# Transposes of batch 0 ahead of the bias products, with a semaphore of their own for the query's constants

### What does this kernel compute?

```python
def _L0_attn_ref(x, w_q, b_q, w_k, b_k, w_v, b_v, w_out, b_out):
    q = jnp.einsum('bsd,ed->bse', x, w_q) + b_q
    k = jnp.einsum('bsd,ed->bse', x, w_k) + b_k
    v = jnp.einsum('bsd,ed->bse', x, w_v) + b_v
    scores = jnp.einsum('bqd,bkd->bqk', q, k) * scaling      # scaling = 1/sqrt(128)
    attn = jax.nn.softmax(scores, axis=-1)
    out = jnp.einsum('bqk,bkd->bqd', attn, v)
    return jnp.einsum('bsd,ed->bse', out, w_out) + b_out

x = _layernorm(x + _L0_attn_ref(x, ...), axis=-1)
x = _layernorm(x + _L0_ffn_ref(x, ...), axis=-1)   # router Wr, br; experts W1, g1, be1, gelu, W2
```

### What was edited?

TensorE's program has the transposes of batch 0 (`project(0, 0)` and `(0, 1)`) between the product w_q^T w_k and the bias products. b_q, b_k and wr_sb signal a semaphore `query_consts_in` and are issued ahead of b_v; b_v, b_out and b_r still signal `consts_in`. VectorE waits for the first three before it makes `bq_cols`, and makes `bv_cols` after the first maximum, behind a wait for the other three. A further semaphore `warm_ready` is declared and not used.

```diff
@@ semaphores @@
+        query_consts_in, warm_ready = sem("query_consts_in"), sem("warm_ready")
@@ SyncE @@
             sp.dma_start(x_tok[0][:], x_v[0]).then_inc(x_in[0], 16)
-            for dst, b in ((bq, b_q), (bk, b_k), (bv, b_v)):
-                sp.dma_start(dst[:], b.rearrange("(d a) -> d a", a=1)).then_inc(consts_in, 16)
-            sp.dma_start(wr_sb[:], w_r).then_inc(consts_in, 16)
+            for dst, b in ((bq, b_q), (bk, b_k)):
+                sp.dma_start(dst[:], b.rearrange("(d a) -> d a", a=1)).then_inc(query_consts_in, 16)
+            sp.dma_start(wr_sb[:], w_r).then_inc(query_consts_in, 16)
+            sp.dma_start(bv[:], b_v.rearrange("(d a) -> d a", a=1)).then_inc(consts_in, 16)
             sp.dma_start(bout_bc[:], b_out.rearrange("(a d) -> a d", a=1).to_broadcast([P, D])).then_inc(consts_in, 16)
             sp.dma_start(br_bc[:], b_r.rearrange("(a d) -> a d", a=1).to_broadcast([P, E])).then_inc(consts_in, 16)
@@ TensorE @@
-            def products_setup():
-                pe.wait_ge(weights_in, 32)
-                pe.matmul(work[:, 0:D], w_rows[0][:], w_rows[1][:], start=True, stop=True).then_inc(setup_pe, 1)
+            def products_setup(step):
+                if step == 0:
+                    pe.wait_ge(weights_in, 32)
+                    pe.matmul(work[:, 0:D], w_rows[0][:], w_rows[1][:], start=True, stop=True).then_inc(setup_pe, 1)
+                    return
                 pe.wait_ge(setup_dve, 1)
                 pe.matmul(value_sum[:, 0:1], w_rows[1][:], bq[:], start=True, stop=True)
...
-            products_setup()
+            products_setup(0)
             pe.wait_ge(ident_ready, 1)
-            for i in range(PROJECTIONS):
-                if i == 4:
-                    pe.wait_ge(setup_dve, 3)
-                project(0, i)
+            project(0, 0)
+            project(0, 1)
+            products_setup(1)
+            project(0, 2)
+            project(0, 3)
+            pe.wait_ge(setup_dve, 3)
+            project(0, 4)
             pe.wait_ge(proj_taken, 4)
             score(0)
@@ VectorE @@
-            dve.wait_ge(consts_in, 96)
-            then(dve.tensor_scalar(bv_cols[:], ones[:], bv[:, 0:1], None, ALU.mult))
+            dve.wait_ge(query_consts_in, 48)
             dve.tensor_scalar(bq_cols[:], ones[:], bq[:, 0:1], None, ALU.mult).then_inc(setup_dve, 1)
...
             project(0, 4)
             maximum(0)
-
+            dve.wait_ge(consts_in, 48)
+            then(dve.tensor_scalar(bv_cols[:], ones[:], bv[:, 0:1], None, ALU.mult))
             then(dve.tensor_scalar(before[:], column[:], partition[:, 0:1], None, ALU.is_gt))
```

### What does the profiler show before the change?

How to read it: one execution, slowest core, us unless ns; L and a number is a source line. 1 busy time by engine, 2 the same in 40 slices (tenths; PEclk the granted TensorE clock), 3 DMA queues, 4 the chain that set the end, 5 groups by cost and what they waited for, 6 DMA issues and landing times.

```text
span 619.3 us, 12382 instructions
## 1 busy us (share of the span) xinstructions
PE 503.4 (81%) x2976; PEld 393.4 (64%) x2976; DVE 450.4 (73%) x2249; ACT 361.7 (58%) x868; POOL 337.2 (54%) x369
## 2 busy tenths in 40 slices
PE   4889999999999999999984159979988178988630
PEld 3667777777777777768763047767766167766520
DVE  2669788988889888898888336767775178777870
ACT  2456887766667665676652016666766066787740
POOL 0010215745557455575666751777777326767775
PEclk9999999999999999999998567989999678888755
DMA  6800001000010000110001464555332144555210
GB/s 174 257 1 3 1 1 37 32 23 23 32 35 32 23 22 32 36 36 23 28 32 37 123 146 102 157 145 132 100 100 60 35 122 138 141 139 152 80 42 1
DMA packets 54678, 43.84 MB, mean 71 GB/s; under 512 B 10826, under 2 KB 48410, under 8 KB 54609
## 3 DMA queue, kind: packets, MB, share of 16 engines
q1 hardware_dynamic: 45392, 25.98, 16.0%
q0 software_dynamic: 9216, 17.07, 8.4%
HBM read 22.73 MB, written 22.35 MB: 73 GB/s over the span
## 4 chain that ended last, share of the span: by engine, by line
PE 51%; DVE 17%; issue 10%; POOL 7%; ACT 5%; DMA 5%; SPq 3%; ACTq 1%; POOLq 0%; DVEq 0%
PE value_sum L566 9%; PE turned L546 8%; PE scores L468 4%; PE scores L470 4%; PE scores L469 4%; POOL out_dram L455 4%; POOL partial_rows L455 3%; DMA partial_rows<-row_out,row_in 3%; PE work L575 3%; PE scores L693 3%; DVE raw_max L963 2%; PE value_sum L468 2%; PE value_sum L693 2%; PE value_sum L470 2%; PE value_sum L469 2%
## 5 line engine op out<-in xcount | busy, mean ns | idle before, releaser
L419 POOL DMA_INDIRECT routed_rows<-x,place x128 | 124.5, 973 | 62.1 <-issue 34.4
L455 POOL DMA_INDIRECT out_dram<-row_out,row_in x80 | 78.8, 984 | 48.3 <-ACT row_out L874 24.3
L455 POOL DMA_INDIRECT partial_rows<-row_out,row_in x80 | 78.8, 985 | 41.5 <-issue 21.9
L755 ACT ACTIVATE probs<-scores,minus_max 128x1024 f32<-128x1024 f32 x64 | 71.6, 1120 | 32.6 <-DVE minus_max L965 32.0
L963 DVE TENSOR_REDUCE raw_max<-scores 128x1 f32<-128x1024 f32 x64 | 78.0, 1220 | 13.5 <-PE scores L470 13.3
L854 ACT ACTIVATE normed<-scores,row_rstd 128x128 f32<-128x128 f32 x160 | 45.7, 369 | 62.4 <-DVE row_rstd L1263 60.3
L1274 DVE BATCH_NORM_STATS2 row_stats<-scores 128x6 f32<-128x128 f32 x160 | 44.6, 292 | 46.0 <-PE scores L693 46.0
L766 ACT COPY pT<-turned 128x512 f32<-128x512 f32 x64 | 37.4, 585 | 69.5 <-PE turned L546 69.0
L864 ACT ACTIVATE actT<-turned,g_cols 128x128 f32<-128x128 f32 x160 | 60.5, 465 | 17.7 <-PE turned L707 17.3
L546 PE MATMUL turned<-ident,probs 128*128 128x128 f32 x512 | 66.6, 273 | 2.5 <-ACT probs L755 2.5
L546 PEld LDWEIGHTS turned<-ident,probs 128*128 128x128 f32 x512 | 59.2, 141 | 12.6 <-ACT probs L755 5.5
(11 more groups left out here) (225 smaller groups left out, 1177.6 us busy)
## 6 DMA issues: line engine op xcount, KB each, us to landing
row_in<-routed_rows SPq DMA_DIRECT2D x160, 66.0 KB
partial_in<-partial_rows SPq DMA_DIRECT2D x80, 64.0 KB
x_tok<-in_L_attn_x_dram SPq DMA_DIRECT2D x8, 512.0 KB, 4.4
routed_rows<-pad_row SPq DMA_DIRECT2D x32, 66.0 KB, 1.9
routed_rows<-x,place POOLq DMA_INDIRECT x128, 2.3
partial_rows<-row_out,row_in POOLq DMA_INDIRECT x80
out_dram<-row_out,row_in POOLq DMA_INDIRECT x80
partial_rows<-pad_row SPq DMA_DIRECT2D x16, 64.0 KB
```

Of the source, the lines that this page charges most:

```text
L419: pool.indirect_dma_start(routed[s], bass.IndirectOffsetOnAxis(ap=place[rows_buffer(C)][:, t, s:s + 1], axis=0), x1[rows_buffer(C)][:, t, ...
L455: pool.indirect_dma_start(target, bass.IndirectOffsetOnAxis(ap=index, axis=0), row_out[g % OUT_BUFFERS][:, t, :], None, bounds_check=size ...
L755: act.activation(probs[s % 2][:], scores[s % 2][:].rearrange("p a b -> p (a b)"), ACT.Exp, bias=minus_max[:, s % 2:s % 2 + 1], accum_out=t ...
```

### What were the times without the change?

| what | value |
|---|---|
| time, median of 3 runs | 619.68 us (618.05 to 620.3) |
| the profiled execution | 621.07 us, span 619.3 us |
| busy share of the span | PE 81%, DVE 73%, ACT 58%, POOL 54% |
| first 5 us / 5 to 10 us / 10 to 15 us: PE busy | 0.79 / 1.22 / 4.45 us |
| issued by SyncE at | w_q 0.73, w_k 1.18, x of batch 0 1.64, b_q 2.12, b_k 2.60, b_v 3.07, wr_sb 3.54, b_out 4.02, b_r 4.49 us |
| bv_cols on VectorE (L904) | 8.24 us, 0.29 us long, after 6.17 us of idle time |

### What did the forecast say?

The prediction took the chain of waits through TensorE's early wait for six small transfers to bound the kernel: 619.7 - 3.7 = 616.0 us, with a small allowance for TensorE's clock 616.3 us, range 614.4 to 619.0 us.

### What happened to the run time?

Run time stayed within half a per cent, down by 0.44%.

| | before | after |
|---|---|---|
| median of 15 runs | 619.68 us (617.16 to 620.53) | 616.28 us (614.72 to 619.86) |
| ratio, with 95% interval | | 0.9956 (0.9941 to 0.9971) |
| profiled execution, span | 619.3 us | 613.9 us |
| first projection starts | 13.00 us | 8.74 us |
| `base_i`, the last step of VectorE before the expert part, starts | 343.02 us | 338.63 us |

A forecast was written before the change was run, and what follows sets the result against it.

The forecast's parts named there:

- The wait lies on the path to the end: First 13 us: TensorE's wait for six small transfers is on the chain that sets the end; 3.7 us carried through.
- Start of the transposes and arrival of the constants: Batch 0: transposes start when x lands at 5.44 us; the query's last constant lands by 5.6 to 6.0 us.
- Length of the pieces up to the first projection: TensorE, batch 0: transposes 1.95 us, products 1.73 us; first projection at about 9.3 in place of 13.00 us.
- `bv_cols` behind the first maximum: VectorE, batch 0: the multiplication making bv_cols, 0.29 us, moves behind the first maximum, where there was a little room.
- TensorE's clock: Batch 0: if the rise near 24.5 us doesn't move forward with the work, 1 to 2 us come back.
- Sum: Whole kernel: 619.7 - 3.7 = 616.0 us, with a small share allowed for the clock: 616.3 us.
- a share for the clock: Small part of the 1 to 2 us lost if TensorE's rise stays put, allowed for in the 616.3 us.
- The other side: TensorE rises much later; 7 us of its pieces between 25 and 40 us take twice as long: 623 us.

### Why the prediction held, and where its terms were off

**The cause.** The changed kernel is faster because the first projection of batch 0 (the product of the transposed x with w_q^T w_k, on TensorE) starts at 8.74 in place of 13.00 us, and nearly all behind it moves along. Before, TensorE waited until 8.78 us, for `bq_cols`, which VectorE could make only when the last of six small transfers had landed at 8.21 us; then came four bias products and eight transposes. Of the six, the products read only b_q, b_k and wr_sb, and the transposes none. Now the transposes start when x is there, at 5.44 us, and the products come behind them, at 7.17 us, when the three constants that they need have landed and `bq_cols` has been ready since 6.14 us. Each half of the change alone gave a lead of 2.50 us (the order: 617.76 us against 619.45) or of 2.67 us (the semaphore: 617.43), both together 4.26 us. With the lead taken away again by seven memsets ahead of the identity matrix, which the transposes need, the kernel took 620.72 us against 619.45, with the first projection at 13.77 us; so nothing else in the change helps or hurts by more than about 1 us.

**The wait lies on the path to the end: right.** With the start held back by nineteen memsets, the first projection came 15.07 us later than before and the kernel took 15.7 us longer (14.2 to 17.2, from four runs). Start and end move one for one, as far as this interval can tell.

**Start of the transposes and arrival of the constants: right.** 5.44 us was forecast and measured for the transposes. The last constant needed, wr_sb, was expected between 5.6 and 6.0 us; `bq_cols` ran from 5.85 us. How long these small transfers take has little to do with their size: b_q, b_k and b_v have 0.5 KB each and took 2.4 to 3.2 us, wr_sb with 8 KB took 2.8. The Trainium skill, in "DMA: Bandwidth & Descriptors", section "Anatomy of one DMA — SWDGE (gpsimd) path", puts a fixed cost of about 2.0 us on every transfer of GpSimd's path. The small ones here are issued by SyncE, by another path, and took 0.4 to 1.2 us more than that; no run here times such a transfer on GpSimd's path.

**Length of the pieces up to the first projection: too long.** The prediction added the busy time of the transposes, 1.95 us, to the distance of the products, 1.73 us, and rounded up, to 9.3 us: 3.86 us behind 5.44. It was 3.30 us: 1.73 us from the first transpose to the first product and 1.57 us from there to the projection. Busy time counts the tail of the last matmul, beneath which the next already runs: that is 0.22 us. The products were 0.16 us shorter because they no longer stand behind a wait: the second began 0.45 us behind the first before, and 0.29 us after. The rounding is the rest. So the lead was 4.26 and not 3.7 us.

**`bv_cols` behind the first maximum, where VectorE was said to have a little room: without cost, though the room was not there.** VectorE worked without a pause from the first maximum of the softmax to the second. The second began 11.76 us behind the first projection, in place of 11.58 before, but the transposes that wait for its softmax came 14.62 us behind it, in place of 14.75.

**TensorE's clock: the main point right, a part missed.** The prediction allowed for a rise that stays where it was while the work moves forward. The rise moved with the work: before, matmuls of 512 columns are 0.43 us apart (1.2 GHz) until 24.3 us, 11.3 us behind the first projection; after, until 19.6 us, 10.8 us behind it; with the late start more than 10.8 us behind it. (The records show a granted clock of 1.00 through these first slow stretches; there the level has to be read from the distance of the matmuls.) What it missed is that the clock can fall again in batch 0: in two of the seven traces without filled gaps it did, granted clock 0.77 and 0.89 in the stretches from 25 and from 30 us of one, 0.95 and 0.70 in the other, and took back 1.6 and 1.5 us of the lead. Both traces had an early rise, 8.7 us behind the first projection, behind it a wait of 1.39 or 1.43 us for the softmax, where the other five had 0.25 to 0.46 us, and an idle time of 1.61 us on TensorE about 1 us ahead of the fall. This last gap stands in all seven traces, so it alone doesn't bring the fall. With six matmuls whose results nobody reads in each of the two gaps of 1.61 us, in a trace with a rise 9.1 us behind the first projection and a wait of 1.27 us for the softmax, the clock didn't fall; that is one trace. The Trainium skill states in "TensorE: Matmul & The Clock Gate", section "Part 1: The HAM clock gate", that the monitor's window is free-running and isn't reset when a kernel starts, so that the point of transition varies from run to run. The traces agree that it varies: two of the same kernel rose at 17.4 and near 19.7 us, with their first projections at 8.71 and 8.74 us. These 2.3 us are more than the 500 ns to either side that the same section names. That the phase of the window decides whether the clock falls later is a guess and not shown.

**Sum: 616.3 us forecast, 616.28 us measured, in part by luck.** The forecast was a gain of 3.4 us: a lead of 3.7 us, less a share for the clock. The lead was 0.6 us larger, and the gain came out smaller than the lead: 2.7 us (1.8 to 3.7) in the first comparison, against 4.26 us at the first projection. The medians alone differ by 3.40 us, as forecast, while the ratio of all the runs says 2.7. Of the two outcomes that were held most likely it was the second: within 0.5% (chance 0.44), and not faster by over 0.5% (0.50). A second comparison of the same two kernels gave 4.8 us (3.4 to 6.1), so the lead lies between the two. The falls of the clock are one source of such scatter. The part of the kernel behind the attention, with the experts, is another: from `base_i`, VectorE's last step before it, to the end of the span it took between 274.3 and 277.6 us over eight traces of kernels that are the same there. A lasting loss of 1 us behind the lead is neither shown nor quite excluded: the lead of 4.26 us alone would give 0.9931, outside the first interval (0.9941 to 0.9971) and inside the second (0.9901 to 0.9945). For each of the two halves of the change, and for the changed kernel with its start held back by two different amounts, the shift of the first projection alone gives a ratio within the measured interval. For the changed kernel with the filler matmuls it doesn't: it was 7.4 us (5.5 to 9.3) faster than the kernel before, with a lead of 4.3 to 4.4 us, and the cause of the rest is open.

**The other side, 623 us by a clock that stays low up to 40 us: didn't come.** The clock rose in every trace before 40.73 us, also with the late start, and the falls that were seen lasted about 4 us and cost 1.5 to 1.6 us each.

### What carries over to other kernels?

Look at the first idle time of the busiest engine and ask which transfer of a shared semaphore ended it, and whether the work behind it reads that transfer; give the early readers a semaphore of their own, and put work whose inputs come first ahead of it in the engine's order. Add the pieces of a pipelined engine from start to start, not by busy time. A gain of half a per cent is near the scatter of runs: compare marks inside the traces (here the first projection and the last step before the expert part), and let a larger artificial delay measure how much of a shift arrives.

### What did the hardware show that was not expected?

TensorE's clock fell while it was still working most of the time (3.54 us of 5 in the stretch of the fall), behind gaps of no more than 1.61 us. In another trace of the same kernel, with 3.50 us of work in the same stretch and the same gap, it stayed up; what had differed was the time of the rise and the wait for the softmax behind it (1.43 against 0.40 us). An early rise was worth nothing in itself: in the trace of the changed kernel with the rise at 17.4 us the second step of scores ended a microsecond sooner, but TensorE then waited 1.43 us for the softmax, and the transposes started at 20.39 us, as in the trace with the late rise (20.43). Twelve matmuls whose results nobody reads, in gaps that existed anyway, delayed nothing (the product behind the first gap stood at 26.48 us, against 26.46 and 26.50 without them), and in the one trace of them the clock stayed up, where the same kernel without them lost 1.6 us in one of two traces.
